# The last stage of a four-layer graph kernel: chunks of 127 rows with the running count as one more row, and the masks made by GpSimd

**Trace summary.** How to read it: one execution, slowest core, us unless ns; L and a number is a source line. 1 busy time by engine, 2 the same in 40 slices (tenths; PEclk the granted TensorE clock), 3 DMA queues, 4 the chain that set the end, 5 groups by cost and what they waited for, 6 DMA issues and landing times.

```text
span 2931.7 us, 35102 instructions
## 1 busy us (share of the span) xinstructions
PE 2842.7 (97%) x13296; PEld 1773.0 (60%) x13296; DVE 2024.8 (69%) x2483; ACT 1656.8 (57%) x1659; POOL 13.2 (0%) x31
## 2 busy tenths in 40 slices
PE   7999999999999999999999999999888999999998
PEld 3446566775678865788747888443334555555554
DVE  2225366875788865898858999432118999999997
ACT  1125355663567754677635777221007888888887
POOL 0000000000000000000000000000000000000000
PEclk9999999999999999999999999999999999999999
DMA  9999999999999999999999999999999999999995
GB/s 345 410 421 397 397 403 421 403 411 395 421 409 368 376 386 421 417 378 378 377 412 402 383 376 376 404 421 421 421 422 396 386 380 396 375 387 386 379 386 222
DMA packets 158934, 1148.16 MB, mean 392 GB/s; under 512 B 18016, under 2 KB 18256, under 8 KB 19504
## 3 DMA queue, kind: packets, MB, share of 16 engines
q1 hardware_dynamic: 157312, 1143.02, 97.3%
q0 software_dynamic: 1088, 2.48, 0.2%
q10 hardware_dynamic: 368, 0.43, 0.0%
HBM read 1143.75 MB, written 2.10 MB: 391 GB/s over the span
## 4 chain that ended last, share of the span: by engine, by line
PE 82%; DMA 14%; DVE 2%; ACT 1%; issue 1%; SPq 0%; ACTq 0%
PE ACC L974 27%; PE ACC L1103 15%; PE ACC L962 14%; DMA raw<-in_at 14%; PE ACC L981 13%; PE PSF L1117 4%; PE PST L1117 4%; PE PSF L1083 1%; DVE lo L675 1%; PE PSF L1061 1%; PE PSF L1065 1%; PE PSF L1056 0%; PE PSF L1058 0%; PE PST L997 0%; ACT hi L490 0%
## 5 line engine op out<-in xcount | busy, mean ns | idle before, releaser
L675 DVE TENSOR_TENSOR lo<-raw,hi 128x1024 fp32r<-128x1024 f32 x896 | 1047.9, 1220 | 293.2 <-ACT hi L490 289.3
L490 ACT CAST hi<-raw 128x1024 fp32r<-128x1024 f32 x896 | 897.2, 1049 | 498.3 <-issue 254.0
L974 PE MATMUL ACC<-hi,T 128*128 128x512 f32 x3584 | 892.4, 391 | 12.8 <-ACT hi L490 8.6
L974 PEld LDWEIGHTS ACC<-hi,T 128*128 128x128 f32 x3584 | 669.1, 188 | 173.3 <-issue 32.9
L962 PE MATMUL ACC<-raw,XF 128*64 128x512 f32 x2816 | 645.5, 600 | 47.4 <-DMA raw<-in_at 44.9
L691 DVE SCALAR_TENSOR_TENSOR M<-raw,M 128x512 bf16<-128x512 f32 x1008 | 637.3, 686 | 42.3 <-PE ACC L1103 25.2
L496 ACT ACTIVATE Wf<-ACC,w_bias 128x1024 fp32r<-128x1024 f32 x512 | 568.1, 1114 | 132.9 <-PE ACC L1103 132.4
L1103 PE MATMUL ACC<-M,rank_b 128*128 128x512 bf16 x2032 | 530.6, 384 | 10.2 <-ACT Wf L496 6.3
L981 PE MATMUL ACC<-lo,T 128*128 128x512 f32 x1792 | 483.7, 391 | 2.1 <-DVE lo L675 1.3
L962 PEld LDWEIGHTS ACC<-raw,XF 128*64 128x64 f32 x2816 | 188.1, 137 | 441.9 <-issue 336.7
L981 PEld LDWEIGHTS ACC<-lo,T 128*128 128x128 f32 x1792 | 335.1, 188 | 78.0 <-DVE lo L675 9.5
(11 more groups left out here) (165 smaller groups left out, 963.4 us busy)
## 6 DMA issues: line engine op xcount, KB each, us to landing
raw<-in_at SPq DMA_DIRECT2D x1088, 1024.0 KB, 7.7
SV<-in_x_cols SPq DMA_DIRECT2D x8, 256.0 KB, 19.9
out<-O POOLq DMA_DIRECT2D x7, 256.0 KB, 6.6
out<-O ACTq DMA_DIRECT2D x1, 256.0 KB, 2.0
w_sb<-in_w POOLq DMA_DIRECT2D x3, 64.0 KB, 9.5
bias<-in_bias_rows ACTq DMA_DIRECT2D x1, 128.0 KB, 10.2
l1w_sb<-in_l_w POOLq DMA_DIRECT2D x2, 64.0 KB, 8.6
rank_f<-in_rank_mats POOLq DMA_DIRECT2D x1, 128.0 KB, 10.0
```

Of the source, the lines that this page charges most:

```text
L490: nc.scalar.copy(hi[:, n % NH, s], raw[:, c % NR, s]).then_inc(hi_done, 1)
L675: tt(lo[:, c % NR, s], raw[:, c % NR, s], hi[:, n % NH, s].bitcast(f32), ALU.subtract).then_inc(lo_done, 1)
L974: ins = mm(acc[:, part], w, hi[:, n % NH, s, part], start=p.opens and s == 0 and i == 0, stop=False)
```

**Timings so far.**

| what | value |
|---|---|
| time, median of 2 runs | 2936.28 us |
| span of the profiled execution | 2931.7 us |
| its TensorE matmul busy time | 2842.7 us (97%) |
| its VectorE busy time | 2024.8 us (69%) |
| its ScalarE busy time | 1656.8 us (57%) |
| its GpSimd busy time | 13.2 us (0%) |
| mean rate of the DMA over the span | 391 GB/s |
| start of the last stage (first mask) | 2202.8 us |
| count products (line 1103), x2032 | 530.6 us |
| weights (line 496), x512 | 568.1 us |
| masks added up (line 691), x1008 | 637.3 us |
| weighing products (line 1117), x1024 | 209.5 + 209.0 us |

**Task.**

```python
def _L3_gnn_ref(input, adj, weight, bias):
    MAX_NEIGH, DECAY = 100, 0.5
    support = input @ weight
    mask = (adj != 0).astype(support.dtype)
    rank = jnp.cumsum(mask, axis=1)
    deg = rank[:, -1:]
    k = jnp.minimum(deg, float(MAX_NEIGH))
    pos = rank - (deg - k)
    w = mask * jnp.where(pos > 0, DECAY ** (k - pos), 0.0)
    return w @ support + bias

x = _layernorm(x + _L0_gnn_ref(x, ..., adj, ...), axis=-1)   # tanh net, adj @ (x B) and row sums
x = _layernorm(x + _L1_gnn_ref(x, adj, ...), axis=-1)        # three products with adj in a row
x = _layernorm(x + _L2_gnn_ref(x, adj, ...), axis=-1)        # mean over neighbours, length 1
x = _layernorm(x + _L3_gnn_ref(x, adj, ...), axis=-1)
```

**Change tried.** The last stage takes chunks of 127 neighbours instead of 128, so that a block has 65 chunks in 33 units (32 of two chunks, one of one chunk), from a second copy of the transposed matrix in HBM that is laid out for this. Partition 0 of each mask tile is free, and for the first chunk of a unit it holds the running count of all chunks before it, so that one pair of products with a triangular matrix (whose row 0 is ones) gives the whole count of that chunk. The second chunk takes two pairs: its own mask, and all of the first chunk's tile including its row 0, with a matrix of ones. GpSimd makes both masks of a unit in one instruction with two comparisons (equal to 0, then that equal to 0). VectorE's part in a unit is the copy of one row of 1024 from PSUM to the mask tile of the next unit. The count of a first chunk always goes to one PSUM bank pair, that of a second chunk to one bank pair and later to two in turn; the sum over a block has one bank pair instead of two. The support is multiplied out again with columns shifted to the chunks of 127, and the steps that finish the last row block of the third layer are put closer together.

```diff
+    R = P - 1
+    NPR = at_tail.shape[0] // NB
+    NCH = (N + R - 1) // R
+    NM = 4
...
-    M, _ = place("M", [P, Q, BLK], bf16, T_at + 6 * block_bytes)
+    M, _ = place("M", [P, NM, 2, BLK], bf16, T_at + 6 * block_bytes)
+    XC, _ = place("XC", [D, BLK + P], f32, hi_at)
+    S_top, _ = place("S_top", [P, 2 * D], f32r, hi_at + 4 * (BLK + P))
...
-    n_all = n_pairs + NB * NB * NP
-    n_chunks = NB * G
+    n_all = n_pairs + NB * NPR
...
-            due("DVE", c + 7, "fin_a", k, r)
+            due("DVE", c + 5, "fin_a", k, r)
             due("ACT", c + 5, "relu", k, r)
-            due("DVE", c + 9, "length", k, r)
-            due("ACT", c + 7, "root", k, r)
-            due("DVE", c + 11, "fin_b1", k, r)
-            due("DVE", c + 12, "fin_b2", k, r)
-            due("ACT", c + 10, "square", k, r)
-            due("DVE", c + 14, "fin_b3", k, r)
-            due("ACT", c + 12, "root", k, r)
-            due("DVE", c + 16, "fin_c", k, r)
-            due("PE", c + 14, "tp", k, r)
-            due("ACT", c + 15, "keep_x", k, r)
-            due("ACT", c + 15, "tt", k, r)
-            due("PE", c + 16, "l3w", k, r)
-            due("ACT", c + 17, "s_hi", k, r)
-            due("DVE", c + 21, "s_lo", k, r)
+            due("DVE", c + 6, "length", k, r)
+            due("ACT", c + 6, "root", k, r)
+            due("DVE", c + 7, "fin_b1", k, r)
+            due("DVE", c + 8, "fin_b2", k, r)
+            due("ACT", c + 8, "square", k, r)
+            due("DVE", c + 9, "fin_b3", k, r)
+            due("ACT", c + 9, "root", k, r)
+            due("DVE", c + 10, "fin_c", k, r)
+            due("PE", c + 11, "tp", k, r)
+            due("ACT", c + 11, "keep_x", k, r)
+            due("ACT", c + 12, "tt", k, r)
+            due("PE", c + 13, "l3w", k, r)
+            due("ACT", c + 13, "s_hi", k, r)
+            due("DVE", c + 14, "s_lo", k, r)
...
-    rank_banks = (ACC[1 - last_acc][:], ACC[last_acc][:])
-    out_acc = (PST, PSF_flat)
+    first_bank, second_banks, out_acc = ACC[1 - last_acc][:], (ACC[last_acc][:], PSF_flat), PST
+
+    def chunks_of(u):
+        return 1 if u % NPR == NPR - 1 else 2
+
+    def tile_no(u, s):
+        return u // NPR * NCH + 2 * (u % NPR) + s
+
+    def seconds_to(u):
+        return u // NPR * (NPR - 1) + u % NPR
+
+    def s_slot(m):
+        return S_top[:] if m == 0 else S[:, G - m, :]
+
+    psf_from = max(c for c in at_c["DVE"] for step, k, r in at_c["DVE"][c] if step == "s_lo") + 1 - n_pairs
+
+    second_bank, bank_before, last_in = {}, {}, {}
+    turn = 0
+    for u in range(-1, NB * NPR):
+        users = [("second", u + 1)] if u + 1 < NB * NPR and chunks_of(u + 1) == 2 else []
+        users += [("rows", I) for step, k, I in (at_c["PE"].get(n_pairs + u, ()) if u >= 0 else ()) if step == "rows"]
+        for user in users:
+            turn = 0 if u + 1 < psf_from else 1 - turn
+            second_bank[user], bank_before[user] = turn, last_in.get(turn)
+            last_in[turn] = user
+    second_bank["rows", NB - 1], bank_before["rows", NB - 1] = 1 - turn, last_in[1 - turn]
 
...
-                    I, o = divmod(c - n_pairs, NB * NP)
-                    J, pr = divmod(NB * NP - 1 - o, NP)
-                s, before = c % NR, c - NR
+                slot, before = c % NR, c - NR
                 if 0 <= before < n_pairs:
                     sp.wait_ge(pair_done, before + 1)
                 elif before >= n_pairs:
-                    sp.wait_ge(half[0], 2 * (before - n_pairs) + 2)
-                    sp.wait_ge(half[1], 2 * (before - n_pairs) + 2)
-                sp.dma_start(raw[:, s], at[(I * NB + J) * NP + pr].rearrange(
-                    "p (s i) -> p s i", s=2)).then_inc(raw_in[s], 16)
+                    sp.wait_ge(mask_done, before - n_pairs + 1)
+                if c < n_pairs:
+                    I, J, pr = pairs[c].I, pairs[c].J, pairs[c].pr
+                    sp.dma_start(raw[:, slot], at[(I * NB + J) * NP + pr].rearrange(
+                        "p (s i) -> p s i", s=2)).then_inc(raw_in[slot], 16)
+                else:
+                    u = c - n_pairs
+                    sp.dma_start(raw[:, slot, 0:chunks_of(u)], at_tail[u].rearrange(
+                        "p (s i) -> p s i", s=2)[:, 0:chunks_of(u)]).then_inc(raw_in[slot], 16)
 
...
+            for u in range(NB * NPR):
+                c, n = n_pairs + u, chunks_of(u)
+                if u < NM:
+                    pool.wait_ge(pair_done, n_pairs - NR + u)
+                else:
+                    pool.wait_ge(first_done, u - NM + 1)
+                pool.wait_ge(raw_in[c % NR], 16 * (c // NR + 1))
+                nc.gpsimd.tensor_scalar(M[:, u % NM, 0:n], raw[:, c % NR, 0:n], 0.0, 0.0, ALU.is_equal,
+                                        ALU.is_equal).then_inc(mask_done, 1)
...
-            def weights(m):
-                act.wait_ge(rank_done, m + 1)
-                if m >= NW:
-                    act.wait_ge(weigh_done, m - NW + 1)
-                nc.scalar.activation(Wf[:, m % NW, :], rank_banks[m % 2], ACT.Exp, scale=-LN2,
-                                     bias=w_bias[:, 0:1]).then_inc(wt_done, 1)
+            def weights(u):
+                for s in range(chunks_of(u)):
+                    t = tile_no(u, s)
+                    if s == 0:
+                        act.wait_ge(first_done, u + 1)
+                        src = first_bank
+                    else:
+                        act.wait_ge(carry_done, seconds_to(u) + 1)
+                        src = second_banks[second_bank["second", u]]
+                    if t >= NW:
+                        act.wait_ge(weigh_done, t - NW + 1)
+                    nc.scalar.activation(Wf[:, t % NW, :], src, ACT.Exp, scale=-LN2,
+                                         bias=w_bias[:, 0:1]).then_inc(wt_done, 1)
 
...
-                act.wait_ge(weigh_done, (I + 1) * G)
-                nc.scalar.copy(OT[:], out_acc[I % 2]).then_inc(ot_done, 1)
+                act.wait_ge(weigh_done, (I + 1) * NCH)
+                if I:
+                    act.wait_ge(rows_done, I)
+                nc.scalar.copy(OT[:], out_acc).then_inc(ot_done, 1)
 
...
-            def count(m):
-                c = n_pairs + m // 2
-                if m % 2 == 0:
-                    dve.wait_ge(raw_in[c % NR], 16 * (c // NR + 1))
-                if m >= Q - 1:
-                    dve.wait_ge(rank_done, m - Q + 2)
-                for h in range(2):
-                    part = slice(h * HALF, (h + 1) * HALF)
-                    src = raw[:, c % NR, 1 - m % 2, part]
-                    if m % G == 0:
-                        ins = ts(M[:, (m + 1) % Q, part], src, 0.0, None, ALU.not_equal)
-                    else:
-                        dve.wait_ge(half[h], m)
-                        ins = stt(M[:, (m + 1) % Q, part], src, 0.0, M[:, m % Q, part], ALU.not_equal, ALU.add)
-                    ins.then_inc(half[h], 1)
...
+            def carry(u):
+                dve.wait_ge(second_done, seconds_to(u) + 1)
+                dve.wait_ge(mask_done, u + 2)
+                copy(M[0:1, (u + 1) % NM, 0, :], second_banks[second_bank["second", u]][0:1, :]).then_inc(carry_done, 1)
 
...
-                    count(2 * (c - n_pairs))
-                    count(2 * (c - n_pairs) + 1)
+                    u = c - n_pairs
+                    if chunks_of(u) == 2:
+                        carry(u)
...
+                        for q in range(Q):
+                            last = mm(PSF[:, q, 0:D], TT[:, q * P:(q + 1) * P], w02[:], start=True, stop=True)
+                    else:
+                        for q in range(Q):
+                            m = Q * r + Q - 1 - q
+                            at_col = BLK * (r + 1) - R * (m + 1) + D - 1
+                            last = mm(PSF[:, q, 0:D], XC[:, at_col:at_col + P], l3w_sb[:], start=True, stop=True)
+                        if r == NB - 1:
+                            last = mm(PSF[:, 0, D:2 * D], XC[:, 0:P], l3w_sb[:], start=True, stop=True)
...
-            def rank(m):
-                pe.wait_ge(half[0], m + 1)
-                pe.wait_ge(half[1], m + 1)
-                if m >= 2:
-                    pe.wait_ge(wt_done, m - 1)
-                terms = [(0, (m + 1) % Q, h) for h in range(2)]
-                if m % G:
-                    terms += [(1, m % Q, h) for h in range(2)]
-                for i, (mat, slot, h) in enumerate(terms):
-                    part = slice(h * HALF, (h + 1) * HALF)
-                    ins = mm(rank_banks[m % 2][:, part], rank_b[:, mat, :], M[:, slot, part], start=i < 2,
-                             stop=i >= len(terms) - 2)
-                ins.then_inc(rank_done, 1)
-
-            def weigh(m):
-                I, o = divmod(m, G)
-                g = G - 1 - o
-                if I == 0 and o % Q == 0:
-                    pe.wait_ge(s_done, o // Q + 1)
-                if o == 0 and I >= 2:
-                    pe.wait_ge(rows_used, I - 1)
```

(214 more changed lines are left out.)

2 lines of the change are left out of this document (removed).

**Effect.** Slower: a run takes 38.1% more time than it did.

The changed kernel takes 4052.95 us (median of 2 runs, 4052.05 to 4053.84) against 2936.28 us: 1.381 times the time before, with a 95% interval of 1.378 to 1.384. The prediction was 2888 us with a range of 2868 to 3070 us.

What follows compares the result with a forecast made beforehand. TensorE was taken to bound the last stage before, transfers after: 689 us becomes 260 x 2.49 = 648 us, 41 us less; with the single bank's cost and closer steps, 48 us off gives 2888 us, range 2868 to 3070 us.

Steps and rivals of the forecast that it cites:

- The bound before: Last stage: TensorE binds, busy 99.94 of 100 us; six products a chunk at 0.224 us, 689 us for 256 pairs.
- The bound that should come next: Last stage after the change: transfers bind at 421 GB/s, 2.49 us for 1 MB, 648 us in all, 41 us less.
- VectorE's small copy and the chain from unit to unit: Last stage: copy of 1024 at most 1.4 us; loop from carry to carry about 2.1 us a unit.
- The first units: First fifteen units of the last stage: single second bank costs about 1 us each, partly hidden by seven buffers.
- the closer steps: Last row block of the third layer: steps put closer together win some time back; no size given.
- The price of GpSimd's mask: Last stage: 128x2048 mask with two comparisons, priced by no row; 1.7 us from VectorE's mask, 3.3 us from GpSimd's memset.
- The way to a slower kernel: Last stage: mask about 3.2 us, above the transfer's 2.49; 832 us against 689, about 3080 us; slower by over 2% 0.29.
- TensorE's lower clock: Last stage, part of the experiments' rival: granted clock 0.67 helps slow the reworked stage, well above 3000 us; no chance given.

**Why the prediction was wrong.**

The main cause: the changed kernel is 1117 us slower because GpSimd takes 7.07 us to make the masks of a unit, 128x2048 from float32 to bf16 with two comparisons, and does this 256 times in a row with nothing between (8 masks of half the size take 3.62 us). Those masks are 1835.4 us and the last stage is as long as they are, but for 13.5 us behind the last one; before the change the whole stage took about 730 us. With the masks alone moved back to VectorE, where one takes 1.20 us, the kernel took 2902.4 us, 1.1% less than the kernel before the change on the same chip (2934.3 us).

- **The bound before.** The prediction said that TensorE bounds the last stage at 0.224 us for each of six products a chunk, 2.69 us for two chunks. That held: with ten products a unit of two chunks, and GpSimd's masks replaced by a cheap copy, a unit took 2.23 us in a stretch in which TensorE had no idle time, against 2.24 computed. ScalarE's two weights of 1.11 us fill the same 2.23 us, so for the new unit the run does not say which of the two is the bound.
- **The bound that should come next.** It said that the transfers then bind at 421 GB/s, 2.49 us a unit. That held too: with the masks on VectorE the last stage ran at 421 GB/s from 2400 to 2800 us, against 380 before.
- **VectorE's small copy and the chain from unit to unit.** The copy of one row of 1024 from PSUM was put at 1.4 us at most and takes 1.21 us. Once two banks took turns, TensorE's waits for it from 2300 to 2850 us came to 0.9 us in all with GpSimd's cheap copy and 8.4 us with VectorE's masks.
- **The first units.** One bank for the second chunk was said to cost about 1 us a unit. With the cheap copy a unit there took 3.68 us against 2.49, so 1.2 us, and some took 4.6 to 5.8 us, where the last row block of the third layer came between. The forecast took 48 us off in all: 41 for the transfers, and 7 that no row gave, for the closer steps less the single bank. What the closer steps won by themselves was not measured. Against the kernel before on the same chip the time fell by 46.4 us with the cheap copy (one run) and by 31.9 us with VectorE's masks, so apart from the mask the sum came within 2 to 16 us. With two opposite terms that no row sized, how much of that is luck stays open.
- **The price of GpSimd's mask: the step that failed.** It was put between 1.7 us, from VectorE's comparison of 512 elements at 423 ns, and 3.3 us, from a GpSimd memset at 1.6 ns an element. It is 7.07 us, 3.37 ns an element, and it is that in every unit: the median is 7.071 and the longest 7.096 us, and the first five, of which the first two ran beside transfers at 405 to 422 GB/s, took 35.33 us together. Neither row was a bound: VectorE's is another engine's price, and a memset reads nothing, converts nothing and compares nothing. The way to a slower kernel was named rightly, a mask above the 2.49 us of the transfer, but with 3.2 us and 3080 us, and the stated range ended at 3070 us, below even that; the sum of the masks with the measured price gives 2200 + 1835 + 14 = 4049 us, the span.
- **What the 7.07 us are made of.** GpSimd's plain copy of 128x2048 with the same conversion took 1.90 us, the form with one comparison 5.37 us, with two 7.07 us. From the sizes 2048 and 1024 that is 0.84, 2.53 and 3.37 ns an element. So going from the copy to the first comparison costs 1.69 ns an element, and the second comparison 0.84 ns more. With one comparison the kernel took 3605.2 us, and with half of each mask given to VectorE 3182.6 us: each time the span less GpSimd's masks was 2214 to 2216 us.

The Trainium skill (GPSIMD Engine Reference, 3.1 Elementwise) gives 769 ns for 512 elements in a tight loop at best, an estimate of 3.1 us for this mask; the measured 7.07 us decides. The Trainium skill (GPSIMD Engine Reference, 4.1 Engine selection) says that GpSimd is roughly at line rate with one input. The plain copy agrees, at 0.84 ns an element, and the comparisons do not, at 2.53 and 3.37 ns.

TensorE's lower clock is not a cause. It was granted 0.63 to 0.69 of full speed in the changed kernel's last stage, where it waited for a mask in every unit, and 1.00 (2.4 GHz) with VectorE's masks. With half of each mask on VectorE it was 0.93 to 0.98, and the time still followed GpSimd. In the changed kernel GpSimd had no idle time at all between its masks, so what TensorE lost was time in which it would have waited.

**What to carry to other kernels.**

An operation that an engine does once in each pass of the inner loop, and that no row of the trace prices on that engine, decides the whole forecast: work out the price at which it becomes the bound (here 2.5 us a unit, 1.2 ns an element, and 260 us for each us above it, as 8 of the 264 masks are of half size) and treat the side beyond it as open, rather than draw bounds from another engine or from an instruction without input. GpSimd took six times VectorE's time for the same masks (7.07 us against 1.20), so VectorE, busy 94.6 us in 100 with them, was still the better place. When a change has two parts, the one that restructures the work can be sound and hidden wholly by the other.

**What the runs showed of the hardware that was not expected.**

GpSimd's price for an elementwise instruction goes up with its operations: 0.84 ns an element for a copy from float32 to bf16, 2.53 with one comparison, 3.37 with two. VectorE's comparison takes 1.20 us for 2048 elements and 0.67 us for 1024, so 0.52 ns for each element more, less than the 423 ns for 512 suggest (0.83).

GpSimd's masks hold up some of VectorE's work, far from all. In the changed kernel the product of the output rows with their scale, which reads two operands in SBUF, took 3.77 us instead of 0.68 (lines for one operation, after and before):

```profile
L954 DVE TENSOR_TENSOR O<-O,RD x8: 692/3774/3776, 3914.1 to 4046.3; 128x512 f32<-128x512 f32 x8
```

```profile
L891 DVE TENSOR_TENSOR O<-O,RD x8: 678/682/692, 2863.0 to 2928.5; 128x512 f32<-128x512 f32 x8
```

The columns are the shortest, the median and the longest in ns. The fast one is the last, when GpSimd had finished. One of the slow ones beside its mask:

```profile
3926.40 7.07 POOL L507 TENSOR_SCALAR M<-raw 128x2048 bf16<-128x2048 f32 x1
...
3927.66 3.77 DVE L954 TENSOR_TENSOR O<-O,RD 128x512 f32<-128x512 f32 x1
```

It ended at 3931.43 us, 2.0 us before the mask did, so it was held by a part of the mask and not by all of it. A tensor_scalar of 128x8, which has one input and took 0.17 us elsewhere, took 5.84 us beside a mask:

```profile
L886 DVE TENSOR_SCALAR st<-st x8: 171/172/5843, 1884.4 to 2258.2; 128x8 f32<-128x8 f32 x8
```

The Trainium skill (SBUF — State Buffer, Who interferes with whom) says that VectorE with two inputs in SBUF contends with a GpSimd instruction that reads SBUF, and the 3.77 us against 0.68 us agree. The carry from PSUM kept its 1.21 us throughout, and VectorE's own masks beside GpSimd's kept 0.67 us in the median, with a longest of 1.53 us. None of this set the time here, since GpSimd did. Why the 128x8 was held and VectorE's masks were hardly delayed stays open.
